# Transposes of the identity into unread PSUM, placed before waits of TensorE in a three-stage fusion kernel

**Profiler page.** How to read it: one execution, slowest core, us unless ns; L and a number is a source line. 1 busy time by engine, 2 the same in 40 slices (tenths; PEclk the granted TensorE clock), 3 DMA queues, 4 the chain that set the end, 5 groups by cost and what they waited for, 6 DMA issues and landing times. The chain is left out here.

```text
span 434.9 us, 6946 instructions; the slowest of 8 cores (431.1 to 434.9 us)
## 1 busy us (share of the span) xinstructions
PE 341.3 (78%) x2368; PEld 182.1 (42%) x2368; DVE 277.1 (64%) x563; ACT 236.9 (54%) x626; POOL 179.0 (41%) x189
## 2 busy tenths in 40 slices
PE   1859568843788989799888968988477789889995
PEld 1212122210366656666665756764323433233322
DVE  1645876875579778978786987933746454456232
ACT  1343211714589888888878966943113463337340
POOL 1196190431553365979578734994021100110000
PEclk9979968985589999999999998998558999899999
DMA  7991300550137004600370000000000006000700
GB/s 185 357 323 25 131 2 0 161 167 1 35 84 210 2 27 102 202 2 14 100 216 2 2 2 2 2 0 2 0 1 2 0 2 146 0 2 3 163 2 18
DMA packets 12967, 29.27 MB, mean 67 GB/s; under 512 B 3556, under 2 KB 9732, under 8 KB 12420
## 3 DMA queue, kind: packets, MB, share of 16 engines
q1 hardware_dynamic: 12932, 28.83, 23.3%
HBM read 23.66 MB, written 5.16 MB: 66 GB/s over the span
## 5 line engine op out<-in xcount | busy, mean ns | idle before, releaser
L1116 ACT ACTIVATE a_e<-a_s,a_nmx 128x384 f32<-128x384 f32 x192 | 109.9, 588 | 10.4 <-DVE a_nmx L1217 9.8
L1217 DVE TENSOR_REDUCE a_nmx<-a_s 128x2 f32<-128x768 f32 x96 | 91.3, 954 | 22.6 <-PE a_s L947 21.4
L958 PE MATMUL a_t<-w,a_e 128*128 128x128 f32 x576 | 80.5, 278 | 0.3 <-DVE a_dt L1255 0.3
L881 POOL TENSOR_SCALAR a_e<-a_e,a_ratio 128x384 f32<-128x384 f32 x96 | 54.6, 587 | 56.4 <-DVE a_ratio L1227 56.2
L958 PEld LDWEIGHTS a_t<-w,a_e 128*128 128x128 f32 x576 | 70.2, 143 | 9.9 <-issue 1.4
L1845 ACT ACTIVATE k_gl<-k_l 128x768 f32<-128x768 f32 x36 | 29.0, 810 | 30.3 <-PE k_l L1769 30.3
L1116 ACT ACTIVATION_READ_ACCUMULATOR a_e<-a_s,a_nmx 128x1 f32 x192 | 40.6, 212 | 0.0
L947 PE MATMUL a_s<-n_ke,n_qe 96*128 96x384 bf16 x96 | 26.9, 369 | 16.7 <-ACT a_e L1116 11.5
L1769 PE MATMUL k_l<-k_hTr,w 64*128 64x384 f32 x144 | 32.9, 536 | 2.5 <-ACT k_gl L1845 1.5
L947 PE MATMUL a_s<-a_ke,a_qe 96*128 96x384 bf16 x96 | 24.2, 334 | 11.5 <-ACT a_e L1116 11.2
L1778 PE MATMUL k_a<-k_gl,w 128*64 128x384 f32 x144 | 31.4, 520 | 0.0
(11 more groups left out here) (371 smaller groups left out, 610.9 us busy)
## 6 DMA issues: line engine op xcount, KB each, us to landing
w<-pack_dram SPq DMA_DIRECT2D x1, 3478.0 KB, 28.3
n_scratch<-n_parts SPq DMA_DIRECT2D x12, 288.0 KB, 2.9
k_wb<-k_gates SPq DMA_DIRECT2D x8, 384.0 KB, 6.7
n_qe<-n_scratch SPq DMA_DIRECT2D x12, 192.0 KB, 3.8
n_ke<-n_scratch SPq DMA_DIRECT2D x12, 192.0 KB, 3.8
a_qe<-n_scratch SPq DMA_DIRECT2D x12, 192.0 KB, 4.4
a_ke<-n_scratch SPq DMA_DIRECT2D x12, 192.0 KB, 3.8
x_r<-x_dram SPq DMA_DIRECT2D x4, 512.0 KB, 10.5
```

The costliest lines, as they stand in the source:

```text
L881: pl.tensor_scalar(second, second, ratio[k][:, u:u + 1], 1.0, ALU.mult, ALU.mult).then_inc(s["scaled"], 1)
L958: mm = pe.matmul(t_ps[at % 2][:, 128 * j:128 * j + 128], E[at % RING][:, m, 128 * j:128 * j + 128], W("ident"), start=(m == 0), stop=(m == ...
L1116: a = act.activation(E[at % RING][:, m, :], s_ps[u % 2][:, m, 0:L], ACT.Exp, bias=nmx[:, u % 4, m:m + 1], accum_out=z[n % 2][:, u, m:m + 1])
L1217: v.tensor_reduce(nmx[:, u % 4, :], s_ps[u % 2][:, :, 0:L], AX_X, ALU.max, negate=True).then_inc(s["mx"], 1)
```

**Old kernel.**

| | before |
|---|---|
| median of three runs | 436.56 us |
| the profiled execution | 436.75 us |
| its span on the slowest core | 434.9 us |
| spans of the 8 cores | 431.1 to 434.9 us |
| mean granted TensorE clock, lowest and highest core | 0.891, 0.914 |
| TensorE matmul busy | 341.3 us (78%), 2368 matmuls |
| VectorE busy | 277.1 us (64%) |
| ScalarE busy | 236.9 us (54%) |
| GpSimd busy | 179.0 us (41%) |

**Task.**

```python
h = tokenizer(x)            # 4x4 patches of x (32,64,64,64): mean as query, layernorm, 8 heads,
                            # softmax over the 16 pixels of a patch, projection -> (32, 256, 64)
h = concatenate([h, txt])   # (32, 384, 64)
h = h + diff_attention(layernorm(h))   # 8 heads, two softmaxes each, sub-norm, sigmoid gate, Wout
h = h + ffn0(layernorm(h))  # shared MLP 64-64-128-64 + 4 experts 64-128-64-64, top 2
h = h + gate_loop(layernorm(h))        # each group has one channel, so the group norm gives its bias
h = h + ffn1(layernorm(h))  # shared + 8 experts 64-256-64, exact gelu, top 2
```

**Modification.** Helpers `keep_busy` are added to the TensorE program of each stage. One call issues a number of transposes of the 128x128 float32 identity, each into 128 columns of a PSUM bank that nobody reads at that time. The calls stand before waits of TensorE or after its last work in a stage. The diff holds 311 such transposes: 134 in the first stage, 119 in the second and 58 in the third. Two calls bring a wait ahead of them (`copied(pe, end - 2)`, and `o_used` at `g_norm` of the second pair), and the calls of the first stage wait until the scores in their bank are read.

```diff
 tok_stage, TensorE
+                def keep_busy(count, scores_read=0):
+
+                    wait_for(pe, s["s1"], scores_read)
+                    for _ in range(count):
+                        pe.transpose(sps[:, 0:128], W("ident"), W("ident"))
                 def queries(m):
+                    keep_busy((14, 8)[m], m)
                     pe.wait_ge(s["qn"], m + 1)
                 def output(n):
+                    keep_busy((8, 22)[n], n + 1)
                     pe.wait_ge(s["rp"], n + 1)
 values(n, last)
                                 stats_back(n + 1)
+                                keep_busy(10, n + 1)
                             pe.wait_ge(s["p2"], n + 1)
                         else:
+                            if not last:
+                                keep_busy((0, 0, 10, 12)[pair])
                             pe.wait_ge(s["b_used"], CH * n + 2 * pair)
 ...
                 queries(0)
+                keep_busy(22)
                 scores(0)
 ...
                 output(1)
+                keep_busy(28)
 attention_stage, TensorE
+                def keep_busy(count, bank=1):
+
+                    for _ in range(count):
+                        pe.transpose(t_ps[bank][:, 384:512], W("ident"), W("ident"))
                         at = U * n + u
+                        if at < LAG_T:
+                            keep_busy(14 if at == 0 else 7)
                         if at + 2 < B * U:
 ...
                         if t:
+                            if at == 2:
+                                keep_busy(14)
                             next_task(t[0], t[1], n + t[2])
 ...
                 next_task("ft", 0, n - 1)
+                copied(pe, end - 2)
+                keep_busy(12, 0)
                 outputs(B * G - 1)
 ...
                 first_ffn(7)
+                keep_busy(32)
                 next_task("ft", 0, n)
                 next_task("ft", 1, n)
                 next_task("op", 0, n)
+                keep_busy(12)
 token_stage, TensorE
+                def keep_busy(count, bank):
+
+                    for _ in range(count):
+                        pe.transpose(bank[:, L:512], W("ident"), W("ident"))
+
+                BUSY = {("f_pick", 0): 8, ("f_l3", 0): 8, ("g_norm", 0): 18, ("f_l20", 1): 8, ("x1", 0): 0, ("g_norm", 1): 16}
                 for step, n in ORDER:
                     stage, _, part = step.partition("_")
+                    if (step, n) in BUSY:
+                        if n > 0 and step == "g_norm":
+                            pe.wait_ge(s["o_used"], O_AT["f_out", n, 0] + 1)
+                            keep_busy(BUSY[step, n], o_ps)
+                        else:
+                            keep_busy(BUSY[step, n], a_ps[0])
```

**After the run.** Change in run time: -1.6%.

The changed kernel takes 429.38 us (median of four runs, 428.80 to 429.94) against 436.32 us before: ratio 0.9838, 95% interval 0.9814 to 0.9861, so 6.9 us or 1.6% faster. It lies inside the range; the likeliest case, 424.5 us, is missed by 4.9 us.

The account below looks back on a forecast made before the run. The prediction took TensorE's own work at the lower clock to set the pace where the change acts. 19 us regained, less 2 for outlasting calls and 5 swallowed, left about 12 us: 424.5 us, between 417 and 432.

Parts of the forecast that it names:

- That the work between the bubbles was limited by the clock, and comes back at nearly half: In slow stretches after idle time, TensorE's work at the lower clock sets the pace; nearly half its busy time returns, 19 us.
- The attention's start: Second stage, slow from 100 to 122 us: about 5 us come back, because units there also wait for ScalarE.
- The first scores: First scores of the first stage: about 3 us come back at the higher clock.
- the second pair's: First stage, the stretch from 58 to 68 us: 3 us come back.
- the end of the attention: End of the attention, after which TensorE idles 4.59 us: 2 us come back.
- the third stage's early part: Third stage, 320 to 327 us: 3 us come back.
- its later stretches: Two later stretches of the third stage: 3 us come back.
- That 5 us are swallowed by transfers and other engines' chains: Deduction of 5 us for gains lost to the transfer of queries and keys and to other engines' chains.
- That 2 us are lost to calls that outlast their bubble, chiefly the sevens: Deduction of 2 us for added calls longer than their idle time, chiefly the sevens and the eight before a second layer.
- the sevens: Calls of 7 transposes between the attention's first units, expected to outlast their bubbles, within the 2 us deduction.
- The other side: Clock still falls, transposes cost 0.25 us each, calls outlast bubbles: about 442 us; slower by over 0.3% had chance 0.07.

**Why the prediction was right in direction and too large in size.**

The kernel went from 436.32 to 429.38 us; 424.5 us was forecast, between 417 and 432. The main cause of the 6.9 us is the granted clock of TensorE. It fell after idle time and now mostly stays up: about 90 us per core at the lower level became 29, from the cores' mean clocks of 0.896 and 0.966. With a quarter of the transposes at the same places the clock fell as before (0.904 and 0.892 on the two dies) and the kernel took 436.65 us, ratio 0.9989 (0.9971 to 1.0007) to the kernel before on the same chip, no gain.

- **That the work between the bubbles was limited by the clock, and comes back at nearly half** (19 us forecast). The mechanism is right: eight matmuls of 2.83 us took 1.51, and TensorE's busy time without the added transposes fell by 25.7 us, from 344.1 to 318.4. The size of what reaches the path was not. The stretches that shrank add up to 12.9 us, 6.1 less than forecast; the rest of the faster work is waited away behind other engines. The attention's start was given 5 us and gave 2.8. Read from the timeline and not tried alone: the chain of scores, VectorE's maxima and ScalarE's exponentials paces the units as soon as TensorE is fast (the score matmuls then wait 0.4 to 0.7 us for ScalarE), and the clock still falls for a few microseconds just after the wait for the queries' and keys' transfer. The first scores gave 1.9 of 3, the second pair's 2.1 of 3, the end of the attention 1.8 of 2, the third stage's early part 2.35 of 3 and its later stretches 1.9 of 3. This is the mis-sized term. The Trainium skill, "TensorE: Matmul & The Clock Gate", section "Terms", puts the penalty at the throttled time times (1 - K/N), one half here. As an estimate from that rule 61 us less would bring 30; the traces show 6.6 us of span, so the measurement decides against it. TensorE's own work did shrink by nearly that much (25.7 us), but 19.1 us of it came back as waits for other engines and as added transposes.
- **That 5 us are swallowed by transfers and other engines' chains.** The kind was right, and less than forecast shows as longer stretches: 1.6 us in the first stage and 0.9 us ahead of the second. Of the first, 1.6 us are shown: with the 22 transposes before the first scores taken out, the scores ended 1.57 us later and the value matmuls started at the same time, 43.73 against 43.77 us, and the kernel took 428.56 us, no more than with them. When the scores come early, VectorE's softmax runs into more of GpSimd's patch sums: an addition takes 1.94 us instead of 0.71 (1.38 in the kernel before), a copy 0.46 instead of 0.23 and a subtraction 1.24 instead of 0.69. The Trainium skill, "SBUF — State Buffer", section "SBUF: two separate sides", says that a VectorE operation with two SBUF inputs and a GpSimd operation share a port pair and the later one waits for the whole instruction; the trace agrees, with the addition ending 0.54 us after the GpSimd operation it met. The 0.9 us before the second stage's first scores were not tried on their own.
- **That 2 us are lost to calls that outlast their bubble, chiefly the sevens.** Too low, and the wrong calls. The prices assumed that the clock stays up, but 12 transposes at the end of the second stage took 2.77 us at the lower level and made the hand-over 1.7 us longer. The 18 before the gate loop's norm took 3.00 us on core 0, and their stretch is 0.95 us longer by the median; they were not taken out alone. The sevens did not cost what was charged to them. Without them the clock fell again, the attention's start took 26.03 us instead of 25.07, and the kernel took 432.26 us, 3 us more by the ratios. Only the 0.96 us in their own stretch are shown to be theirs: 0.55 us by the median were lost ahead of them, and the slowest core had low stretches of its own in the first and the third stage, where nothing was changed.
- **Not foreseen: lost time that moves.** Once the program's timing shifts, the clock falls on some cores where it had not, as for 1.1 us by the median (2 us on four cores) in the first layers of the second FFN. Without the 12 transposes at the end of the second stage the hand-over was 2.0 us shorter, yet the kernel took 431.17 us, ratio 0.9870 (0.9831 to 0.9908) where the full change has 0.9838. The early third stage lost 1.45 us, and the last stretch, in which five cores fell to the lower clock between 380 and 386 us, lost 2.80. So the cost of that call is shown where it stands, and that removing it helps is not.
- **The sum.** Gains of 12.9 us where 19 were forecast, 2.5 swallowed (forecast 5), 2.7 for calls that outlast their bubble (forecast 2) and 1.1 for lost time that moved (forecast 0) make 6.6 us of span. The term for the slow work was 6.1 us too large, and the term for swallowed gains, 2.5 us too large as well, hid part of it; in that the forecast was lucky.
- **The other side**, 442 us if the clock fell all the same: it did at single calls, not in general (0.966 against 0.896).
- The stages' parts nearly add up: the third stage's calls alone gave 0.9950, the second's alone 0.9931, together 0.9881. That leaves 0.0043 for the first's, which were not run alone, and the intervals of the three ratios leave open nearly as much.

What stays open: how much of the 6.3 us given back could be kept. The slowest of eight cores sets the time, and in the runs of the changed kernel the cores' spans went from 422.5 to 428.2 us at mean clocks of 0.982 to 0.961; no run pins down why one core draws the low stretch.

**What to carry to other kernels.**

Filling TensorE's idle time can lift its clock, but a microsecond at the lower clock is worth what the path loses in it: here about a tenth, 6.6 of 61 us, though TensorE's own work shrank by 25.7. Sum only matmuls that no other engine's chain is waiting beside, follow each gain to the next wait before counting it, and price the fill at the lower clock wherever the clock has already fallen. Judge fill by the end time of all cores, over several executions: a call that costs 2 us where it stands gained nothing when it was taken out, and a run can lose time at places that its edit did not touch.

**What the runs showed of the hardware that was not expected.**

- A quarter of the fill gave no part of the gain (0.9989), while the full fill gave 1.6%: the answer to the amount is not proportional.
- The clock can stay low while TensorE is busy throughout: between 380 and 386 us, in the kernel without the 12 transposes at the end of the second stage, it was busy for 6.00 of 6.00 us on all eight cores, at a granted clock of 0.50 on four, 0.57 on a fifth and 1.00 on the other three, with the same program. Ahead of it stood, on all eight, a wait of 1.72 us for the second router's norm, which the kernel before passed with its matmuls at full speed (0.92 us for four on both sides of it).
- Two engines that shared no data slowed each other: a VectorE addition of 0.71 us took 1.94 us beside GpSimd's sums, and GpSimd's sum, 1.28 us in the kernel before, took 1.60.
